# An adaptive-norm transformer pair on eight cores: the second tile's attention product ahead of the first tile's norm

## The chip, the cores and the metric

The kernel runs on all 8 cores of one Trainium2 chip. Each core computes the output rows of 512 of the 4096 tokens. The metric is device microseconds of the slowest core, lower is better.

## The reference, cut to what matters

The input is 4096 tokens of 256 features in fp32. The change touches the first part alone, four attention layers that each end in a feed-forward pair:

```python
for i in range(4):                               # LAYERS
    residual = x
    q, k, v = x @ Wq[i] + bq[i], x @ Wk[i] + bk[i], x @ Wv[i] + bv[i]
    Q, K = elu(q) + 1, elu(k) + 1
    KV, Ksum = sum_s(K * v), sum_s(K)
    V = Q * KV / (Q * Ksum + 1e-6)
    x = ln(gelu(gelu(V @ Wo[i] + bo[i])) + residual) * ln1_s[i] + ln1_b[i]
    residual = x
    x = ln(gelu(gelu(x @ W1[i] + b1[i]) @ W2[i] + b2[i]) + residual) * ln2_s[i] + ln2_b[i]
```

After it come a mixture of experts, a gated linear attention and a routed feed-forward layer, which the change leaves alone.

## The kernel before, in words

Activations lie with features on the 128 partitions (KC = 2 chunks) and tokens along the free axis. KV and Ksum need all tokens, so every core does layers 0 to 2 on all 4096 tokens, and layer 3's second half on its own window. A layer has three stages.

- **Projections** (`project`): keys, values and queries of nine tiles (`TILES`: 256 tokens, seven of 512, 256), summed into `tot` (L1000).
- **Prologue**: the last three queries (`fill`), then the attention part of tile 0.
- **Turns** (`turn(L, j)`): turn j does the feed-forward pair of tile j (FC = 8 steps of a first product, L121 to L126, and a second one, L887 to L891, which follows BEHIND = 3 steps later), and in gaps between its steps the attention part of tile j + 1, the values of tile j + 2 and the last norm of tile j - 1. Layer 3 has two tiles only (`WINDOW_TILES`: 320 and 512 tokens) and so turns 0 and 1.

Each fp32 product is three matmuls of high and low parts: high weights by high input (L121, L887), low weights by high input (L122, L888), high weights by low input (L126, L891). The low part of an activation is a subtraction on another engine.

The attention part of a tile is a chain over all engines. VectorE makes V in two halves, each a `denominator` (L1011) and a `quotient` (a reciprocal, L1017, and a product, L1019). ScalarE copies it to `v_h` (L693, `v_high`), GpSimd subtracts to `v_l` (L573, `v_low`). TensorE multiplies by Wo into PSUM banks 4 and 5 (`product_a`, 12 matmuls). ScalarE does two gelus (L701, L703, `gelus_a`). VectorE adds the residual (L1028, `sum_a`). TensorE transposes to token rows (L135, `tokens_a`). VectorE measures mean and variance (L211, L215, L218, `measure_a`), GpSimd raises to the power -0.5 (L230, `norm_a`), VectorE normalises (L223, `norm_a`), TensorE transposes back (L142, `channels_a`), ScalarE evacuates twice, to `x_h` (L709) and `x1` (L712, `evac_norm_a`), and VectorE subtracts to `x_l` (L1043, `rest_a`). Then the first products of that tile can start; each tile's first four matmuls need `x_h` alone, the rest `x_l`. The last norm (`tokens_b`, `measure_b`, `norm_b`, `channels_b`, banks 6 and 7, buffers `f2` and `yn_b`, which is `f2` seen by token rows) is alike. `ga` and `yn_a` are one buffer too.

The order is written out by hand, the same on each engine's in-order queue. `attention_steps(j)` gives the steps of turn j behind which TensorE does product, token transposes and transposes back; `last_norm_steps(j)` those of the last norm (and GpSimd's step for it); `values_in(L, j)` gives (tile, half, step) behind which ScalarE and GpSimd do `v_high` and `v_low`. The engines meet at semaphores only. `keep_busy` (L149) issues transposes of the identity whose result nobody reads. In turn 0 before the change, tile 1's product stands behind step 1, its token transposes behind step 3. VectorE's prologue does values (0,0), (0,1), (1,0), sum and measure of tile 0, denominator (1,1), norm of tile 0, quotient (1,1), then `rest_a`. SP's queue loads weights for the projections; it waits for none of the moved steps.

PE's prologue before:

```python
product_a(L, 0)
keep_busy(pe, ps, 6, ident, 9)
tokens_a(L, 0)
keep_busy(pe, ps, 6, ident, 20)
channels_a(L, 0)
keep_busy(pe, ps, 6, ident, 9)
```

Of the kernel before, what the change touches and what calls it, by code (L numbers as in the profile page):

```python
# [374 lines left out]
def layers(nc, m, io):  # L375

    ctx = ExitStack()
    with ctx:
# [124 lines left out]
        def attention_steps(j):  # L503

            return {0: (1, 3, 7), 1: (2, 5, 7)}.get(j, (0, 4, 6))

        def last_norm_steps(j):

            return (4, 9, 5) if j == END else (1, 6, 2)

        def values_in(L, j):

            n = len(tiles(L))
            steps = {0: [(2, 0, 3)], 1: [(2, 1, 1), (3, 0, 5), (3, 1, 7)]}.get(j, [(j + 2, 0, 3), (j + 2, 1, 7)])
            return [x for x in steps if x[0] < n]
# [30 lines left out]
        def _(pool):  # L546
# [32 lines left out]
            def prologue(L):  # L579
                v_low(L, 0, 0)  # L580
                v_low(L, 0, 1)
                norm_a(L, 0)
                v_low(L, 1, 0)
                v_low(L, 1, 1)

            def turn(L, j):
                v, attn, ffn, norm = parts(L, j)
                g, w = g_of(L, j), tiles(L)[ffn][1]
                for n in range(FC):
                    if n == last_norm_steps(j)[2] and norm is not None:  # L590
                        norm_b(L, norm)
                    if n == {0: 5, 1: 5}.get(j, 4) and attn is not None:
                        norm_a(L, attn)
                    pool.wait_ge(s["h_s"], g * FC + n + 1)
                    pool.tensor_tensor(h_l[:, n % R_HH, 0:w], hf[:, n % R_HF, 0:w], h_h[:, n % R_HH, 0:w].bitcast(F32), ALU.subtract).then_inc(s["h_l_s"], 1)  # L595
                    for t, c, after in values_in(L, j):
                        if n == after:
                            v_low(L, t, c)
# [13 lines left out]
        def _(act):  # L612
# [81 lines left out]

            def gelus_a(L, t):
                w, g = tiles(L)[t][1], g_of(L, t)

                wait(act, s["back_a"], g)
                for c in range(KC):
                    act.wait_ge(s["wo_mm"], KC * g + c + 1)  # L700
                    act.activation(ga[:, c, 0:w], ps[:, 4 + c, 0:w], ACT.Gelu_apprx_tanh, bias=vec(L, "bo", c)).then_inc(s["g1_s"], 1)  # L701
                act.wait_ge(s["g1_s"], KC * (g + 1))
                act.activation(ga[:, :, 0:w], ga[:, :, 0:w], ACT.Gelu_apprx_tanh).then_inc(s["g2_s"], 1)  # L703

            def evac_norm_a(L, t):
                w, r = tiles(L)[t][1], t % 2
                act.wait_ge(s["back_a"], g_of(L, t) + 1)
                for c in range(KC):
                    e = act.activation(x_h[:, r, c, 0:w], ps[:, 4 + c, 0:w], ACT.Identity, bias=vec(L, "ln1_b", c), scale=vec(L, "ln1_s", c))  # L709
                e.then_inc(s["xh_s"], 1)  # L710
                for c in range(KC):
                    act.activation(x1[:, r, c, 0:w], ps[:, 4 + c, 0:w], ACT.Identity, bias=vec(L, "ln1_b", c), scale=vec(L, "ln1_s", c)).then_inc(s["evac_a"], 1)  # L712

# [4 lines left out]
            def prologue(L):  # L718
# [10 lines left out]
                gelu_table()  # L729
                gelus_a(L, 0)  # L730
                if late:
                    positives(L, late[1])
                    positives(L, late[2])
                evac_norm_a(L, 0)
                v_high(L, 1, 0)
                v_high(L, 1, 1)

            def turn(L, j):
# [15 lines left out]
                for n in range(FC):  # L754
                    hidden(n)
                    if n == {0: 1, 1: 3}.get(j, 1) and attn is not None:
                        gelus_a(L, attn)
# [21 lines left out]
        def _(pe):  # L779
            def tokens_b(L, t):  # L780
# [46 lines left out]
            def product_a(L, t):  # L827
                g, w = g_of(L, t), tiles(L)[t][1]
                pe.wait_ge(s["v_h_s"], KC * (g + 1))

                wait(pe, s["evac_a"], KC * g)
                for c in range(KC):
                    products(pe, ps[:, 4 + c, 0:w], [(*wpair(W_O, k, D, c), v_h[:, k, 0:w], v_l[:, k, 0:w]) for k in range(KC)],
                             between=(lambda: pe.wait_ge(s["v_l_s"], KC * (g + 1))) if c == 0 else None).then_inc(s["wo_mm"], 1)

            def tokens_a(L, t):
                pe.wait_ge(s["y1_s"], g_of(L, t) + 1)
                to_tokens(pe, ps, 4, ga, tiles(L)[t][1], ident).then_inc(s["tr_a"], 1)
# [81 lines left out]
        def _(dve):  # L920
# [104 lines left out]
            def sum_a(L, t):  # L1025
                a, w = tiles(L)[t]
                dve.wait_ge(s["g2_s"], g_of(L, t) + 1)
                dve.tensor_tensor(ga[:, :, 0:w], ga[:, :, 0:w], xcur[:, :, a:a + w], ALU.add).then_inc(s["y1_s"], 1)  # L1028

            def measure_a(L, t):  # L1030
                g, w = g_of(L, t), tiles(L)[t][1]
                dve.wait_ge(s["tr_a"], g + 1)
                statistics(dve, ps, 4, w, s["st_a"], s["ag_a"], s["var_a"], g + 1, m.stats_a, m.mv_a, m.veps_a, 1e-6)

            def norm_a(L, t):
                dve.wait_ge(s["rs_a"], g_of(L, t) + 1)
                normalise(dve, ps, 4, tiles(L)[t][1], yn_a, m.mv_a, m.rstd_a).then_inc(s["nm_a"], 1)

# [1193 lines left out]
```

## Time and profile before

| what | value |
|---|---|
| three runs | 1657.82, 1555.47, 1661.45 us (median 1657.82) |
| the profiled execution | 1546.84 us |
| its span, slowest core | 1545.2 us (cores 1540.5 to 1545.2) |
| mean granted TensorE clock | 0.960 to 0.974 of full speed |
| busy: PE, DVE, ACT, POOL | 90%, 61%, 59%, 45% |
| HBM | 30 GB/s over the span |

The profile is of one execution on its slowest core. PE is TensorE's matmuls and PEld its weight loads, DVE is VectorE, ACT ScalarE, POOL GpSimd. Times are microseconds from the span's start. "PEclk" is the granted TensorE clock; 1.00 is 2.4 GHz and 0.50 is 1.2 GHz. In rows of time the bracket gives the idle time of that engine before the group and who ended it.

### The profile page before, as it was taken

The numbers are of one execution on the slowest core, as the hardware profiler recorded it, in microseconds if no ns is written. First come the engines' busy times: TensorE is split into PE (matmuls) and PEld (weight loads), VectorE is DVE, ScalarE is ACT, GpSimd is POOL, SyncE is SP. The second block draws the span as 40 slices with busy tenths as digits, with TensorE's granted clock in tenths as the row PEclk, the third lists the DMA queues.
The fourth block names the chain that finished last, engine by engine and source line by source line (L and its number), as shares of the span: only waits on it lengthen the run. The fifth ranks groups of instructions, "written<-read, shape, count | busy, mean of one in ns | idle before, by whom it ended". The sixth has DMA issues, their size and how long they took to land. (4 is left out here: it accounts for less than half of the span.)

```text
span 1545.2 us, 23323 instructions; the slowest of 8 cores (1540.5 to 1545.2 us)
## 1 busy us (share of the span) xinstructions
PE 1394.6 (90%) x7165; PEld 1166.9 (76%) x7165; DVE 946.7 (61%) x1760; ACT 909.9 (59%) x1486; POOL 702.5 (45%) x527
## 2 busy tenths in 40 slices
PE   6897999999987999998978999999788899986697
PEld 6776788888776888887767878887676887775575
DVE  6467688754667788645675887536743674845401
ACT  2785566665885656657865666657455676534111
POOL 2442456546424555545424556455343664305111
PEclk9998999999998999999999999999998999998799
DMA  7110000000110000000100000001401424040000
GB/s 213 55 62 1 1 1 1 1 1 1 50 34 1 1 1 1 1 1 15 52 18 1 1 1 1 1 1 28 130 6 42 130 91 109 20 140 1 1 1 14
DMA packets 15808, 47.56 MB, mean 31 GB/s; under 512 B 1204, under 2 KB 6716, under 8 KB 12872
## 3 DMA queue, kind: packets, MB, share of 16 engines
q1 hardware_dynamic: 15688, 46.07, 10.1%
q8 instruction: 62, 1.02, 0.3%
q14 instruction: 58, 0.48, 0.1%
HBM read 45.52 MB, written 0.55 MB: 30 GB/s over the span
## 5 line engine op out<-in xcount | busy, mean ns | idle before, releaser
L595 POOL TENSOR_TENSOR h_l<-hf,h_h 128x512 fp32r<-128x512 f32 (+2 forms) x232 | 280.8, 1219 | 218.9 <-ACT h_h L750 218.4
L121 PE MATMUL ps<-x_h,whi 128*128 128x512 f32 (+2 forms) x824 | 309.7, 381 | 13.4 <-ACT h_h L750 4.5
L747 ACT ACTIVATE hf<-ps,prm 128x512 f32<-128x512 f32 (+2 forms) x232 | 148.1, 639 | 279.1 <-PE ps L126 199.7
L122 PE MATMUL ps<-x_h,wlo 128*128 128x512 f32 (+2 forms) x824 | 300.4, 369 | 0.0
L126 PE MATMUL ps<-x_l,whi 128*128 128x512 f32 (+2 forms) x824 | 240.4, 373 | 25.4 <-DVE x_l L1043 19.4
L126 PEld LDWEIGHTS ps<-x_l,whi 128*128 128x128 f32 x824 | 149.4, 191 | 58.2 <-issue 32.0
L121 PEld LDWEIGHTS ps<-x_h,whi 128*128 128x128 f32 x824 | 157.1, 191 | 47.7 <-issue 22.9
L122 PEld LDWEIGHTS ps<-x_h,wlo 128*128 128x128 f32 x824 | 157.3, 191 | 23.4
L887 PE MATMUL ps<-h_h,whi 128*128 128x512 f32 (+2 forms) x464 | 170.1, 371 | 0.0
L888 PE MATMUL ps<-h_h,wlo 128*128 128x512 f32 (+2 forms) x464 | 168.5, 368 | 0.0
L1017 DVE RECIPROCAL V<-V 128x512 f32<-128x512 f32 (+2 forms) x50 | 146.0, 2921 | 5.2
L750 ACT ACTIVATE h_h<-ps,prm 128x512 fp32r<-128x512 f32 (+2 forms) x232 | 147.4, 635 | 0.0
L891 PE MATMUL ps<-h_l,whi 128*128 128x512 f32 (+2 forms) x464 | 133.6, 369 | 3.7 <-POOL h_l L595 3.7
L563 POOL TENSOR_TENSOR x_l<-xcur,x_h 128x1024 fp32r<-128x1024 f32 (+3 forms) x32 | 68.8, 2153 | 83.9 <-DVE x_h L934 83.9
L641 ACT ACTIVATE neg<-ps,nprm 128x512 f32<-128x512 f32 (+3 forms) x130 | 80.5, 642 | 43.3 <-PE ps L126 42.2
L573 POOL TENSOR_TENSOR v_l<-V,v_h 128x512 fp32r<-128x512 f32 (+2 forms) x50 | 61.2, 1227 | 96.5 <-ACT v_h L693 96.5
L887 PEld LDWEIGHTS ps<-h_h,whi 128*128 128x128 f32 x464 | 87.3, 188 | 15.9
L888 PEld LDWEIGHTS ps<-h_h,wlo 128*128 128x128 f32 x464 | 87.5, 189 | 15.1
L891 PEld LDWEIGHTS ps<-h_l,whi 128*128 128x128 f32 x464 | 83.6, 188 | 20.0 <-issue 4.3
L1043 DVE TENSOR_TENSOR x_l<-x,x_h 128x512 fp32r<-128x512 f32 (+2 forms) x58 | 44.0, 775 | 67.4 <-ACT x L712 67.3
L956 DVE SCALAR_TENSOR_TENSOR neg<-ps,neg 128x512 f32<-128x512 f32 (+3 forms) x72 | 42.6, 629 | 61.0 <-ACT neg L647 61.0
L230 POOL TENSOR_TENSOR rstd_a<-veps_a,minus_half 128x4 f32<-128x4 f32 (+2 forms) x37 | 36.0, 972 | 93.7 <-DVE veps_a L218 77.4
(330 smaller groups left out, 2972.8 us busy)
## 6 DMA issues: line engine op xcount, KB each, us to landing
xcur<-in_wmoe SPq DMA_DIRECT2D x9, 1024.0 KB, 6.3
stage_b<-in_wl SPq DMA_DIRECT2D x16, 320.0 KB, 3.1
wide<-in_wmoe SPq DMA_DIRECT2D x5, 1024.0 KB, 6.1
xt<-in_x SPq DMA_DIRECT2D x8, 512.0 KB, 7.5
stage_b<-in_wl SPq DMA_DIRECT2D x16, 256.0 KB, 2.8
xcur<-in_wf SPq DMA_DIRECT2D x4, 1024.0 KB, 11.4
wide<-in_wmod SPq DMA_DIRECT2D x2, 1536.0 KB, 13.7
stage_a<-in_wl SPq DMA_DIRECT2D x4, 768.0 KB, 5.4
```

Of the source, the lines that this page charges most:

```text
L121: pe.matmul(out, wh, mh, start=start and i == 0, stop=False)
L122: pe.matmul(out, wl, mh, start=False, stop=False)
L126: mm = pe.matmul(out, wh, ml, start=False, stop=stop and i == k - 1)
L563: pool.tensor_tensor(lo[:, :, 0:w], xcur[:, :, a:a + w], hi[:, :, 0:w].bitcast(F32), ALU.subtract).then_inc(s["xa_l_s"], 1)
L595: pool.tensor_tensor(h_l[:, n % R_HH, 0:w], hf[:, n % R_HF, 0:w], h_h[:, n % R_HH, 0:w].bitcast(F32), ALU.subtract).then_inc(s["h_l_s"], 1)
L641: act.activation(out[:, c, 0:w], ps[:, bank + c, 0:w], ACT.Relu, bias=vec(L, bias, c, nprm), scale=-1.0).then_inc(done, 1)
L747: act.activation(hf[:, n % R_HF, 0:w], ps[:, n % R_BANK, 0:w], ACT.Gelu_apprx_tanh, bias=vec(L, "b1", n))
L750: act.activation(h_h[:, n % R_HH, 0:w], ps[:, n % R_BANK, 0:w], ACT.Gelu_apprx_tanh, bias=vec(L, "b1", n)).then_inc(s["h_s"], 1)
L887: pe.matmul(ps[:, 2 + c, 0:w], wh, h_h[:, n % R_HH, 0:w], start=n == 0, stop=False)
L888: pe.matmul(ps[:, 2 + c, 0:w], wl, h_h[:, n % R_HH, 0:w], start=False, stop=False)
L891: mm = pe.matmul(ps[:, 2 + c, 0:w], weight(whi, W_2, n, D, c), h_l[:, n % R_HH, 0:w], start=False, stop=n == FC - 1)
L1017: dve.reciprocal(out, out).then_inc(s["rec_s"], 1)
```

## The change

Tile 1's V is made whole in the prologue, and its attention product, gelus and norm go through PSUM banks 6 and 7 and the buffers `f2` and `yn_b`, so that they need not wait for tile 0's norm in banks 4 and 5. In the prologue the product of tile 1 stands on TensorE between tile 0's token transposes and its transposes back; `keep_busy` counts go from 9, 20, 9 to 30, none, 9, the last ones in bank 3 behind a wait for the last late query's bank. On ScalarE `gelus_a` is split: tile 1's first gelu stands before tile 0's evacuation, its second one after it. Turn 0 then only sums, transposes and norms tile 1. The half (2,0) of tile 2's V is made around that norm (denominator before, quotient after), its `v_high` and `v_low` come behind step 7. In turn 1, VectorE does value (2,1) before `sum_b`, the product moves to step 3, the transposes back to step 8, tile 0's last norm to steps 3 and 7 with its VectorE part behind `sum_a`. `tokens_b` of tile 0 now waits for tile 1's evacuation, as it shares the banks.

```diff
         def attention_steps(j):
-            return {0: (1, 3, 7), 1: (2, 5, 7)}.get(j, (0, 4, 6))
+            return {0: (None, 2, 7), 1: (3, 5, 8)}.get(j, (0, 4, 6))
+        def bank_a(t):
+            return 6 if t == 1 else 4
+        def ga_of(t):
+            return f2 if t == 1 else ga
+        def rows_a(t):
+            return yn_b if t == 1 else yn_a
         def last_norm_steps(j):
-            return (4, 9, 5) if j == END else (1, 6, 2)
+            return {1: (3, 7, 5), END: (4, 9, 5)}.get(j, (1, 6, 2))
...
-            steps = {0: [(2, 0, 3)], 1: [(2, 1, 1), (3, 0, 5), (3, 1, 7)]}.get(j, [(j + 2, 0, 3), (j + 2, 1, 7)])
+            steps = {0: [(2, 0, 7)], 1: [(2, 1, 1), (3, 0, 5), (3, 1, 7)]}.get(j, [(j + 2, 0, 3), (j + 2, 1, 7)])
...
@@ gpsimd
             def prologue(L):
                 v_low(L, 0, 0)
                 v_low(L, 0, 1)
-                norm_a(L, 0)
                 v_low(L, 1, 0)
                 v_low(L, 1, 1)
+                norm_a(L, 0)
...
-                    if n == {0: 5, 1: 5}.get(j, 4) and attn is not None:
+                    if n == {0: 4, 1: 7}.get(j, 4) and attn is not None:
                         norm_a(L, attn)
...
@@ scalar
                 gelu_table()
                 gelus_a(L, 0)
+                v_high(L, 1, 0)
                 if late:
                     positives(L, late[1])
                     positives(L, late[2])
+                v_high(L, 1, 1)
+                first_gelu_a(L, 1)
                 evac_norm_a(L, 0)
-                v_high(L, 1, 0)
-                v_high(L, 1, 1)
+                second_gelu_a(L, 1)
...
-                    if n == {0: 1, 1: 3}.get(j, 1) and attn is not None:
+                    if j and n == {1: 4}.get(j, 1) and attn is not None:
                         gelus_a(L, attn)
...
@@ tensor, tokens_b
-                if t == 0 and fill(L):
-                    pe.wait_ge(*read_of(L, "q", fill(L)[0]))
+                if t == 0:
+                    pe.wait_ge(s["evac_a"], KC * (g_of(L, 1) + 1))
...
@@ tensor, prologue
                 product_a(L, 0)
-                keep_busy(pe, ps, 6, ident, 9)
+                keep_busy(pe, ps, 6, ident, 30)
                 tokens_a(L, 0)
-                keep_busy(pe, ps, 6, ident, 20)
+                product_a(L, 1)
                 channels_a(L, 0)
-                keep_busy(pe, ps, 6, ident, 9)
+                if fill(L):
+                    pe.wait_ge(*read_of(L, "q", fill(L)[2]))
+                keep_busy(pe, ps, 3, ident, 9)
...
@@ vector
                 value(L, 1, 0)
+                value(L, 1, 1)
                 sum_a(L, 0)
                 measure_a(L, 0)
-                denominator(L, 1, 1)
                 norm_a(L, 0)
-                quotient(L, 1, 1)
                 rest_a(L, 0)
...
                 if j == 0:
+                    sum_a(L, attn)
                     if v is not None:
-                        value(L, v, 0)
-                    sum_a(L, attn)
+                        denominator(L, v, 0)
                     measure_a(L, attn)
                     norm_a(L, attn)
+                    if v is not None:
+                        quotient(L, v, 0)
                     rest_a(L, attn)
                     return
-                sum_b(L, norm)
                 if j == 1 and attn is not None:
                     value(L, attn, 1)
-                if v is not None and j > 1:
+                sum_b(L, norm)
+                if v is not None:
                     value(L, v, 0)
                 measure_b(L, norm)
-                if j == 1:
-                    norm_b(L, norm)
-                    if v is not None:
-                        value(L, v, 0)
                 if attn is not None:
                     sum_a(L, attn)
-                if j > 1:
-                    norm_b(L, norm)
+                norm_b(L, norm)
```

## Rows read from the trace of the kernel before

**Rows 1.** The page, part 1: busy time, share, instructions, of each engine.

```profile
PE 1394.6 (90%) x7165; PEld 1166.9 (76%) x7165; DVE 946.7 (61%) x1760; ACT 909.9 (59%) x1486; POOL 702.5 (45%) x527
```

**Rows 2.** Stages in a table: start:end, length, each engine's busy time, TensorE clock, DMA.

```profile
140.67:162.48 21.81, 19.55 (x125) 17.70 (x125) 11.24 (x20) 12.97 (x26) 8.34 (x10) 0.87 0.00 1
162.48:195.04 32.56, 29.83 (x133) 23.66 (x133) 24.01 (x33) 18.18 (x30) 15.01 (x13) 0.95 0.00 2
473.15:494.32 21.17, 18.91 (x124) 17.27 (x125) 11.24 (x20) 12.98 (x26) 8.33 (x10) 0.90 0.00 1
494.32:526.54 32.22, 29.66 (x132) 23.57 (x133) 24.02 (x33) 18.17 (x30) 15.20 (x13) 0.95 0.00 1
804.69:825.50 20.81, 18.55 (x125) 16.91 (x125) 11.14 (x19) 12.98 (x26) 8.34 (x10) 0.92 0.01 1
825.50:857.92 32.42, 29.70 (x132) 23.70 (x133) 23.94 (x33) 18.18 (x30) 15.20 (x13) 0.95 0.00 1
1127.08:1150.36 23.28, 21.98 (x125) 20.29 (x125) 6.47 (x17) 13.42 (x25) 8.08 (x9) 0.88 0.01 2
```

**Rows 3.** VectorE in order of time, prologue of layer 0: start, length, line, operation, idle before.

```profile
126.62 0.75 DVE L1019 SCALAR_TENSOR_TENSOR x<-wide,tot,x 128x512 f32<-128x512 f32 x1
...
128.10 0.69 DVE L1028 TENSOR_TENSOR ga<-ga,xcur 128x512 f32<-128x512 f32 x1 [0.74 <-ACT ga L703]
...
131.43 0.48 DVE L1011 TENSOR_SCALAR x<-wide,tot 128x512 f32<-128x512 f32 x1
...
133.51 3.34 DVE L1017 RECIPROCAL x<-x 128x512 f32<-128x512 f32 x1
...
137.63 2.89 DVE L1043 TENSOR_TENSOR x_l<-x,x_h 128x256 fp32r<-128x256 f32 x2
```

**Rows 4.** TensorE in order of time, prologue of layer 0.

```profile
133.75 0.63 PE L142 MATMUL ps<-ident,ga 128*128 128x128 f32 x4 [0.19 <-DVE ga L223]
...
140.67 0.77 PE L126 MATMUL ps<-x_l,whi 128*128 128x256 f32 x2 [4.21 <-DVE x_l L1043]
```

**Rows 5.** The table again, three stretches of turns 0 and 1.

```profile
141.00:144.00 3.00, 3.00 (x12) 2.71 (x12) 2.98 (x1) 1.68 (x4) 0.93 (x2) 0.50 0.03 5
144.00:147.00 3.00, 3.00 (x9) 2.34 (x9) 1.13 (x2) 0.69 (x1) 0.53 (x1) 0.62 0.00 0
169.00:172.00 3.00, 2.84 (x8) 2.06 (x9) 1.97 (x3) 0.89 (x2) 2.83 (x3) 0.70 0.02 5
```

**Rows 6.** GpSimd in order of time, prologue of layer 0.

```profile
137.06 3.18 POOL L573 TENSOR_TENSOR v_l<-x,v_h 128x512 fp32r<-128x512 f32 x2 [4.57 <-ACT v_h L693]
```

**Rows 7.** TensorE and VectorE in order of time, turn 0 of layer 0.

```profile
150.61 1.06 PE L135 MATMUL ps<-ident,ga 128*128 128x128 f32 x8 [1.28 <-DVE ga L1028]
...
157.59 1.06 PE L142 MATMUL ps<-ident,ga 128*128 128x128 f32 x8 [0.22 <-DVE ga L223]
...
160.97 1.36 DVE L1043 TENSOR_TENSOR x_l<-x,x_h 128x512 fp32r<-128x512 f32 x2 [3.53 <-ACT x L712]
```

**Rows 8.** ScalarE in order of time, prologue and turn 0 of layer 0.

```profile
134.47 1.02 ACT L709 ACTIVATE x_h<-ps,prm 128x256 fp32r<-128x256 f32 x2 [4.59 <-PE ps L142]
...
148.08 1.06 ACT L703 ACTIVATE ga<-ga 128x1024 f32<-128x1024 f32 x1
```

**Rows 9.** TensorE in order of time, turn 1 of layer 0.

```profile
168.98 0.47 PE L121 MATMUL ps<-v_h,whi 128*128 128x512 f32 x1 [2.57 <-ACT v_h L693]
```

**Rows 10.** VectorE, then TensorE in order of time, prologues of layers 1 to 3.

```profile
461.08 0.69 DVE L1028 TENSOR_TENSOR ga<-ga,xcur 128x512 f32<-128x512 f32 x1 [0.98 <-ACT ga L703]
...
792.61 0.69 DVE L1028 TENSOR_TENSOR ga<-ga,xcur 128x512 f32<-128x512 f32 x1 [1.00 <-ACT ga L703]
...
1113.54 0.83 DVE L1028 TENSOR_TENSOR ga<-ga,xcur 128x640 f32<-128x640 f32 x1
...
1120.02 0.89 PE L142 MATMUL ps<-ident,ga 128*128 128x128 f32 x6 [2.48 <-DVE ga L223]
...
1127.08 0.87 PE L126 MATMUL ps<-x_l,whi 128*128 128x320 f32 x2 [3.97 <-DVE x_l L1043]
```

More of the change, by code:

```diff
@@ L693, in v_high, with first_gelu_a, second_gelu_a, gelus_a @@
                 act.activation(v_h[:, c, 0:w], room_of_v(v)[:, c, 0:w], ACT.Identity).then_inc(s["v_h_s"], 1)
-            def gelus_a(L, t):
+            def first_gelu_a(L, t):
                 w, g = tiles(L)[t][1], g_of(L, t)
-                wait(act, s["back_a"], g)
+                if t != 1:
+                    wait(act, s["back_a"], g)
                 for c in range(KC):
                     act.wait_ge(s["wo_mm"], KC * g + c + 1)
-                    act.activation(ga[:, c, 0:w], ps[:, 4 + c, 0:w], ACT.Gelu_apprx_tanh, bias=vec(L, "bo", c)).then_inc(s["g1_s"], 1)
+                    act.activation(ga_of(t)[:, c, 0:w], ps[:, bank_a(t) + c, 0:w], ACT.Gelu_apprx_tanh, bias=vec(L, "bo", c)).then_inc(s["g1_s"], 1)
+            def second_gelu_a(L, t):
+                w, g = tiles(L)[t][1], g_of(L, t)
                 act.wait_ge(s["g1_s"], KC * (g + 1))
-                act.activation(ga[:, :, 0:w], ga[:, :, 0:w], ACT.Gelu_apprx_tanh).then_inc(s["g2_s"], 1)
+                act.activation(ga_of(t)[:, :, 0:w], ga_of(t)[:, :, 0:w], ACT.Gelu_apprx_tanh).then_inc(s["g2_s"], 1)
+            def gelus_a(L, t):
+                first_gelu_a(L, t)
+                second_gelu_a(L, t)
             def evac_norm_a(L, t):
@@ L708, in evac_norm_a @@
                 for c in range(KC):
-                    e = act.activation(x_h[:, r, c, 0:w], ps[:, 4 + c, 0:w], ACT.Identity, bias=vec(L, "ln1_b", c), scale=vec(L, "ln1_s", c))
+                    e = act.activation(x_h[:, r, c, 0:w], ps[:, bank_a(t) + c, 0:w], ACT.Identity, bias=vec(L, "ln1_b", c), scale=vec(L, "ln1_s", c))
                 e.then_inc(s["xh_s"], 1)
                 for c in range(KC):
-                    act.activation(x1[:, r, c, 0:w], ps[:, 4 + c, 0:w], ACT.Identity, bias=vec(L, "ln1_b", c), scale=vec(L, "ln1_s", c)).then_inc(s["evac_a"], 1)
+                    act.activation(x1[:, r, c, 0:w], ps[:, bank_a(t) + c, 0:w], ACT.Identity, bias=vec(L, "ln1_b", c), scale=vec(L, "ln1_s", c)).then_inc(s["evac_a"], 1)
             def gelu_table():
@@ L829, in product_a @@
                 pe.wait_ge(s["v_h_s"], KC * (g + 1))
-                wait(pe, s["evac_a"], KC * g)
+                if t != 1:
+                    wait(pe, s["evac_a"], KC * g)
                 for c in range(KC):
-                    products(pe, ps[:, 4 + c, 0:w], [(*wpair(W_O, k, D, c), v_h[:, k, 0:w], v_l[:, k, 0:w]) for k in range(KC)],
+                    products(pe, ps[:, bank_a(t) + c, 0:w], [(*wpair(W_O, k, D, c), v_h[:, k, 0:w], v_l[:, k, 0:w]) for k in range(KC)],
                              between=(lambda: pe.wait_ge(s["v_l_s"], KC * (g + 1))) if c == 0 else None).then_inc(s["wo_mm"], 1)
@@ L837, in tokens_a @@
                 pe.wait_ge(s["y1_s"], g_of(L, t) + 1)
-                to_tokens(pe, ps, 4, ga, tiles(L)[t][1], ident).then_inc(s["tr_a"], 1)
+                to_tokens(pe, ps, bank_a(t), ga_of(t), tiles(L)[t][1], ident).then_inc(s["tr_a"], 1)
             def channels_a(L, t):
                 pe.wait_ge(s["nm_a"], g_of(L, t) + 1)
-                to_channels(pe, ps, 4, yn_a, tiles(L)[t][1], ident).then_inc(s["back_a"], 1)
+                to_channels(pe, ps, bank_a(t), rows_a(t), tiles(L)[t][1], ident).then_inc(s["back_a"], 1)
             def prologue(L):
@@ L1027, in sum_a @@
                 dve.wait_ge(s["g2_s"], g_of(L, t) + 1)
-                dve.tensor_tensor(ga[:, :, 0:w], ga[:, :, 0:w], xcur[:, :, a:a + w], ALU.add).then_inc(s["y1_s"], 1)
+                dve.tensor_tensor(ga_of(t)[:, :, 0:w], ga_of(t)[:, :, 0:w], xcur[:, :, a:a + w], ALU.add).then_inc(s["y1_s"], 1)
             def measure_a(L, t):
@@ L1032, in measure_a @@
                 dve.wait_ge(s["tr_a"], g + 1)
-                statistics(dve, ps, 4, w, s["st_a"], s["ag_a"], s["var_a"], g + 1, m.stats_a, m.mv_a, m.veps_a, 1e-6)
+                statistics(dve, ps, bank_a(t), w, s["st_a"], s["ag_a"], s["var_a"], g + 1, m.stats_a, m.mv_a, m.veps_a, 1e-6)
             def norm_a(L, t):
                 dve.wait_ge(s["rs_a"], g_of(L, t) + 1)
-                normalise(dve, ps, 4, tiles(L)[t][1], yn_a, m.mv_a, m.rstd_a).then_inc(s["nm_a"], 1)
+                normalise(dve, ps, bank_a(t), tiles(L)[t][1], rows_a(t), m.mv_a, m.rstd_a).then_inc(s["nm_a"], 1)
             def rest_a(L, t):
```

## The prediction, made blind

> **What bounds the kernel now.** I read the busy times first. TensorE has work for 90% of the span, VectorE for 61% [rows 1], so a change on the other engines pays only where TensorE stands still or runs slowly. A table by stage shows where that is. In layer 0, turn 0 lasts 21.81 us at a mean granted clock of 0.87, and turn 1 lasts 32.56 us at 0.95; layers 1 and 2 repeat this (21.17 and 20.81; 32.22 and 32.42), and in layer 3 turn 0 takes 23.28 us at 0.88 [rows 2]. I cut each stage where TensorE resumes after waiting for x_l, the low part of the tile's input, since that wait is the hinge. Then I read VectorE and TensorE in order of time in layer 0. In the prologue, the norm of tile 0 has the four transposes back at 133.75, yet TensorE waits 4.21 us for x_l and resumes only at 140.67 [rows 4]: VectorE first does a 3.34 us reciprocal and a product for tile 1's second value, and then the two x_l subtractions take 2.89 us together [rows 3], while GpSimd is busy with v_l for 3.18 us [rows 6]. After that gap the granted clock is 0.50, which is 1.2 GHz, from 141 to 144 and 0.62 from 144 to 147 [rows 5], just where tile 1's attention product (12 matmuls of 512 columns) sits in turn 0. Two more waits follow: 1.28 us for the sum of tile 1 at 150.61 [rows 7] and 2.57 us for v_h of tile 2 at 168.98 in turn 1 [rows 9].
>
> **The prologue, layer 0.** All four value halves now come before sum_a(0). VectorE's product for value (1,0) starts at 126.62 and lasts 0.75; the fourth value is one denominator (0.48), one reciprocal (3.34) and one product (0.75), with about 0.2 between them, 4.7 in all [rows 3]. So sum_a(0) starts at 132.0 and not at 128.10: 3.9 later. In the old order, sum start to the transposes back was 133.75 - 128.10 = 5.65 [rows 3, 4], of which about 0.4 is the slow clock of that stretch; I take 5.2, as layer 1 shows more directly (sum at 461.08 [rows 10]; the same chain). The transposes back start at 137.2. From there x_h (two, 1.02) starts after 0.72 and x1, as long, follows [rows 8], so x1 ends at 139.85. VectorE now has nothing between norm and x_l and GpSimd is idle. Two subtractions of 256 columns took 2.89 beside GpSimd, two of 512 took 1.36 without it [rows 3, 7]; I take 0.9 for two of 256, the second behind x1's last part. TensorE resumes at 140.4, against 140.67 before. The 3.9 us that were put in front are thus paid by the 4 that stood between norm and x_l. Bounds: 139.9 (no latency) and 142.4 (subtractions as long as before).
>
> Tile 1's product goes beside this. Its last v_h comes at 132.75, its v_l by 134.2, so its 12 matmuls run from 133.4 to 136.3 at about 0.235 each (a step below, 12 matmuls of half the columns, takes 1.43), ahead of the transposes at 137.2. At 1.2 GHz, as in the 0.50 stretch where TensorE was busy throughout [rows 5], each takes twice that and it would end at 138.5, 1.3 too late. The 30 ident transposes that replace 9 cost nothing: VectorE works on the value meanwhile. In layer 0 that stretch ran slowly, so they last until about 132.6, and the gap is 0.2 us.
>
> **The prologues of layers 1 to 3.** Sums started at 461.08, 792.61 and 1113.54 [rows 10]; they now wait for value (1,1), until 464.75, 796.3 and 1118.2. By the same 8.4 us from sum to resumption, layer 1 resumes at 473.15 and layer 2 at 804.7, exactly as before [rows 2]. In layer 3, whose first tile has 320 columns, sum to transposes was 6.5, and evacuation 3.7 more: it resumes at 1128.4 against 1127.08 [rows 10], 1.3 later.
>
> **Turn 0.** Of TensorE's work it loses tile 1's product. The second gelu of tile 1 (1.06 [rows 8]) now stands on ScalarE after x1 and ahead of the first hidden pair: it ends at 140.8. The first step's matmuls end at 140.75, so the pair is late by under 0.1. VectorE's sum of tile 1 (1.23) ends at 142.15. Steps 1 and 2 end at 142.55 (a 0.5 us wait for the first h_h among them), and the transposes of tile 1 follow with no wait. From there, 157.59 - 150.61, less the 0.22 wait, was 6.76 for eight transposes and four steps [rows 7], so a step is 1.43; five steps now follow the transposes (they moved from step 3 to 2), 0.82 + 5 x 1.43, and the transposes back start at 150.5. The norm is there by 149.5 (before, the transposes back waited only 0.22 for it, 6.9 after the token transposes began [rows 7]) and costs nothing. From the transposes back to the resumption in turn 1 it was 162.48 - 157.59 = 4.89 [rows 2, 7]: x_h, x1 and x_l of 512 columns, 1.36 for the last. So turn 1 resumes at 155.4. The value of tile 2 is not in that path: its quotient (4.1) fits between norm and x_l, ending at 153.9, with x1's first part at 153.75. Turn 0 takes 15.0 us. Against 21.81, 21.17 and 20.81 that saves 6.8, 6.2 and 5.8. In layer 3 a step of 320 columns is 1.43 x 320/256 = 1.79 or a little less; by the same walk turn 0 takes 17.0 and saves 6.3.
>
> A price hides here. v_low(2,0) on GpSimd now starts at 155.15, as the second x_l part ends. The rows show 2.89 against 1.36 for such neighbours [rows 3, 7]; were the overlap full, x_l would take 2 us more in each of three layers, and the sum would lose 6. I take 0, since the overlap by the walk is 0.2 us. The Trainium skill, page "Advanced Engine Details and Errata", section "VectorE Performance Modes", says that VectorE's second SBUF port is shared with GpSimd, so that two-port instructions and GpSimd's block each other; by this rule too only the time of overlap is paid.
>
> **Turn 1, layer 0.** VectorE does value (2,1) first, 155.3 to 160.05; its v_h is there at 160.8 and its v_l at 162.2. TensorE reaches step 3 (the product's new place) at 159.05 and, after first product 3, second product 0 and four transposes of tile 0, stands at 162.2 with both parts ready: the 2.57 and the slow 12 matmuls after it (a clock of 0.70 [rows 5], some 2 us) go. The sum of tile 2 now waits for gelus placed after hidden 4 (the second 1.06 [rows 8], the two first ones together about the same), until 170.4, so the token transposes at step 5 wait 1.15. GpSimd takes the deviation after h_l 6, at 176.9; the norm ends at 179.9, ahead of step 8. Then value (3,1), 4.7, and x_l, 1.3, bring VectorE to 185.8, while TensorE is through at 183.7 and its four first matmuls at 184.6: it waits 1.3. Turn 1 takes 155.4 to 185.95 = 30.55 and saves 2.0; in layers 1 and 2, from 32.22 and 32.42, 1.7 and 1.9 [rows 2]. In layer 3 turn 1 has no third tile; only norms move by a step, 0. Later turns run the same order: nothing else moves.
>
> **The sum.** Layer 0: 0.3 + 6.8 + 2.0 = 9.1. Layer 1: 6.2 + 1.7 = 7.9. Layer 2: 5.8 + 1.9 = 7.7. Layer 3: 6.3 - 1.3 = 5.0. Together 29.7. Off goes a clock term. In layers 1 to 3 the 30 transposes end 2.1 to 3.9 us before the sum is there, and before 168.98 a wait of 2.57 was followed by 0.70 [rows 5, 9]. If tile 1's product runs at 1.2 GHz, the transposes back come 0.5 to 1.6 late. I take 0.9 in each of three layers, 2.7 (ends 0 and 15, the latter with the slow stretch reaching into turn 0 in each layer). That leaves 27.0. The profiled execution took 1546.84 (span 1545.2), so I predict 1520 us, 1.7% less. The median of the runs shown, 1657.82, lies 7% above that execution and a third run at 1555.47 near it; the sum stands for executions like the profiled one.
>
> The Trainium skill, page "TensorE: Matmul & The Clock Gate", Part 1, says that "the default state is throttled, and activity releases the throttle". Taken strictly, each of the new gaps would cost a slow stretch, the end of 15 and so the small-gain rival below; the trace has both (a wait of 4.21 with 0.50 after it [rows 4, 5]; and 2.48 before 1120.02, where six transposes still took 0.89 [rows 10]).
>
> **Rivals.**
> Faster by over 2% (under 1516; chance 0.30). The clock term is zero (1517), and the waits that I left in turn 1 (1.15 and 1.3 in each of three layers) shrink by half, 3.7: 1513. For it: the steps were walked with every latency. Against it: walks miss waits more often than they invent them.
> Small gain (1528 to 1547; 0.16). The clock falls after the gaps around tile 1's product, costing about 2.4 for it and 1.3 in turn 0 in every layer: 29.7 - 15 gives 1532. VectorE's longer line in turn 1 would act alike: were its sum_a(2) one step (2.8) later, the end of turn 1 goes with it, 8.4 in three layers: 1528.
> Slower than before (0.04). TensorE's clock stays at 1.2 GHz through the whole of turn 0, since its small steps keep waiting on ScalarE: 11.3 us of matmuls double, 45 in four layers, less 29.7: 1562. It decides from 7.5 us of slow work more per layer. Over 2% (1578) needs 4 us of turn 1 too. Against it: in the old turn 0 the clock was back by 147 [rows 5, 7].
> The forecast itself (1516 to 1528) has 0.50. Two per cent, 31 us, is about what a measurement of this kernel can tell from no change. So faster 0.30, within 0.67, slower 0.03; the range is 1506 to 1538.
>
> **What would show it.** Right: TensorE resumes near 140.4 with no 4 us wait, and tile 1's product lies before tile 0's transposes back; turn 0 is 15 us long and turn 1 30.5, in all three wide layers; VectorE has no value between norm and x_l of tile 0. Wrong: a granted clock near 0.5 in turn 0, a wait for v_l at step 3 of turn 1, an x_l pair of over 2 us in turn 1, or later turns that are longer than before.

## The result and the profile after

The changed kernel's profiled execution took 1522.21 us, against 1546.84 before: 24.6 us less. Over the runs the ratio to the kernel before is 0.9831, with a 95% interval from 0.9803 to 0.9859; the forecast was 1520 us, which is 0.983 of the profiled execution before. In some runs the cores of one die got a lower clock and the time was several per cent longer, so that the medians over all runs (1522.18 and 1606.64) do not compare, and the ratios here leave such runs out. A later measurement of the same kernel gave 0.9844 (0.9831 to 0.9857).

The page's first part, of the changed kernel, shows that the work is the same and TensorE's busy time is 9 us shorter (before: [rows 1]):

```profile
PE 1385.3 (91%) x7169; PEld 1157.4 (76%) x7169; DVE 937.6 (62%) x1760; ACT 909.4 (60%) x1486; POOL 697.8 (46%) x527
```

The same seven stages in a table (start:end, length, busy times of PE, PEld, DVE, ACT, POOL, granted clock, DMA). They are cut again where TensorE resumes behind x_l. This trace's slowest core is core 5, before it was core 1, and the rows up to the balance below are of core 5:

```profile
143.08:158.30 15.22, 14.09 (x113) 13.41 (x113) 11.34 (x20) 10.62 (x24) 7.37 (x10) 1.00 0.00 1
158.30:189.30 31.00, 28.69 (x133) 22.28 (x133) 23.30 (x33) 18.22 (x31) 15.77 (x14) 1.00 0.00 1
468.80:484.05 15.25, 14.06 (x112) 13.38 (x113) 11.33 (x20) 10.61 (x24) 7.30 (x10) 1.00 0.01 2
484.05:515.05 31.00, 28.68 (x132) 22.23 (x133) 23.42 (x33) 18.23 (x31) 15.78 (x14) 1.00 0.00 1
793.14:808.69 15.55, 14.10 (x113) 13.43 (x113) 11.34 (x20) 10.62 (x24) 7.12 (x10) 1.00 0.01 2
808.69:839.69 31.00, 28.70 (x133) 22.22 (x133) 23.30 (x33) 18.23 (x31) 15.76 (x14) 1.00 0.00 1
1110.20:1127.48 17.28, 16.66 (x112) 15.91 (x113) 6.46 (x16) 11.36 (x23) 7.96 (x9) 1.00 0.01 1
```

Each of the seven clocks is now 1.00, where [rows 2] had 0.87 to 0.95. Turn 0 lasts 15.22, 15.25 and 15.55 us, turn 1 31.00 in all three wide layers, and turn 0 of layer 3 17.28. VectorE in order of time in the prologue of layer 0 (start, length, line, operation, idle before) has the reciprocal of value (1,1) ahead of the sum and nothing between the norm and x_l:

```profile
129.87 3.35 DVE L1040 RECIPROCAL x<-x 128x512 f32<-128x512 f32 x1
...
134.00 0.68 DVE L1051 TENSOR_TENSOR ga<-ga,xcur 128x512 f32<-128x512 f32 x1
...
142.05 0.89 DVE L1066 TENSOR_TENSOR x_l<-x,x_h 128x256 fp32r<-128x256 f32 x2 [3.13 <-ACT x L730]
```

The sum starts at 134.00. `tot` came at 118.79 here and at 116.78 in the trace before, so 134.00 is 132.0 on the old axis, as predicted, and 3.9 later than in [rows 3]. The pair of x_l takes 0.89 instead of 2.89. TensorE in the same stretch:

```profile
128.00 3.44 PE L149 MATMUL ps<-ident 128*128 128x128 f32 x30
...
134.83 0.63 PE L135 MATMUL ps<-ident,ga 128*128 128x128 f32 x4 [3.39 <-DVE ga L1051]
...
139.64 0.60 PE L142 MATMUL ps<-ident,ga 128*128 128x128 f32 x4
...
143.08 0.48 PE L126 MATMUL ps<-x_l,whi 128*128 128x256 f32 x2 [0.62 <-DVE x_l L1066]
```

The 30 ident transposes were through in 3.44 us on this core, so TensorE stood still for 3.39, and tile 1's product, which follows the four token transposes, ran slowly, as the table's line for 135 to 138 shows (clock 0.57). The transposes back start at 139.64 without a wait of their own, about 0.6 later than the norm would have let them (on core 0 they start 1.14 behind the norm's start, here 1.71), and turn 0 resumes at 143.08 behind a wait of 0.62, where [rows 4] had 4.21.

```profile
135.00:138.00 3.00, 3.00 (x11) 2.43 (x10) 1.25 (x6) 0.00 (x0) 2.01 (x2) 0.57 0.00 0
```

In turn 1, TensorE's waits for the sum of tile 2 and for x_l of tile 2 are where the prediction put them (1.15 and 1.3):

```profile
174.95 1.07 PE L135 MATMUL ps<-ident,ga 128*128 128x128 f32 x8 [1.02 <-DVE ga L1051]
...
189.30 0.70 PE L126 MATMUL ps<-x_l,whi 128*128 128x512 f32 x2 [1.12 <-DVE x_l L1066]
```

VectorE in turns 0 and 1 shows where the overlap fell that I had priced at 0: x_l of tile 1 keeps its 1.36, and it is the denominator behind it, beside GpSimd's v_low(2,0) (158.01 to 159.30), that grows from 0.48 to 1.52. The third row is the wait of 3.03 us for GpSimd's deviation in turn 1, of which more below:

```profile
156.79 1.36 DVE L1066 TENSOR_TENSOR x_l<-x,x_h 128x512 fp32r<-128x512 f32 x2 [0.43 <-ACT x L730]
...
158.07 1.52 DVE L1034 TENSOR_SCALAR V<-wide,tot 128x512 f32<-128x512 f32 x1
...
181.34 1.90 DVE L223 TENSOR_SCALAR ga<-ps,mv_a,rstd_a 128x256 f32<-128x256 f32 x4 [3.03 <-POOL rstd_a L230]
```

The trace holds all cores, and for the balance I use core 0, on which tile 1's product was on time in all three wide layers of the changed kernel. This is core 0 of the kernel before, turns 0 and 1 of layer 0:

```profile
142.40:163.19 20.79, 18.54 (x124) 16.89 (x125) 11.25 (x20) 12.95 (x26) 8.33 (x10) 0.92 0.00 1
163.19:195.40 32.21, 29.64 (x132) 23.66 (x133) 24.00 (x33) 18.15 (x30) 15.15 (x13) 0.95 0.01 2
```

Turn 0 was 20.79 us there, not the 21.81 that core 1 shows in [rows 2]. On core 0 a layer, from one `tot` to the next, went from 330.78 to 324.04 (layer 0), 331.02 to 324.27 (layer 1) and 320.82 to 313.97 (layer 2), 6.7 to 6.9 us less each; in layer 3, `tot` to turn 1's resumption went from 48.54 to 43.80. That adds up to 25.1 us. The same sum over the slowest cores, core 1 before and core 5 after, is 24.9 us, and their spans differ by 24.5 (1545.2 and 1520.7).

One more stretch differs, and the prediction has no term for it. In layer 0 of the changed kernel the time from x_l of tile 2 to the next `tot`, the later turns and the projections, is 255.7 us on core 0 and 257.3 on core 5 (before: 255.8 on both). TensorE's clock at the end of the last turn is the difference: these are the 12 us from 244 us behind `tot` on, in the table for core 0 and then for core 5:

```profile
363.24:375.24 12.00, 10.31 (x86) 9.94 (x85) 6.24 (x16) 4.92 (x12) 8.23 (x10) 1.00 0.01 1
362.79:374.79 12.00, 10.31 (x72) 9.96 (x71) 4.76 (x11) 4.38 (x11) 7.35 (x8) 0.86 0.01 1
```

Layer 0 has these 1.3 to 1.6 us on five of the eight cores, four of them cores on which tile 1's product ran slowly; core 3 has both in layer 2. None of the cores has them in the kernel before.

### The profile page after: what moved, and what is told of

Same layout as the page of the kernel before. It is cut to its first block and busy times, and to the rows that moved or that the text cites. A ratio compares the mean times of both kernels' runs of the same rounds, so it can differ in the third digit from the quotient of the medians.

```text
span 1520.7 us, 23327 instructions; the slowest of 8 cores (1514.2 to 1520.7 us)
## 1 busy us (share of the span) xinstructions
PE 1385.3 (91%) x7169; PEld 1157.4 (76%) x7169; DVE 937.6 (62%) x1760; ACT 909.4 (60%) x1486; POOL 697.8 (46%) x527
## 3 DMA queue, kind: packets, MB, share of 16 engines
q8 instruction: 62, 1.02, 0.3%
## 5 line engine op out<-in xcount | busy, mean ns | idle before, releaser
L1066 DVE TENSOR_TENSOR x_l<-x,x_h 128x512 fp32r<-128x512 f32 (+2 forms) x58 | 35.9, 630 | 70.5 <-ACT x L730 70.3
L230 POOL TENSOR_TENSOR rstd_b<-veps_b,minus_half 128x4 f32<-128x4 f32 (+2 forms) x36 | 46.6, 1294 | 65.7 <-DVE veps_b L218 43.4
```

## The experiments

In all tables "A" is the time from `tot` to the start of x_l of tile 1 on VectorE (prologue and turn 0), "B" from there to x_l of tile 2 (turn 1) and "layer" from `tot` of layer 0 to `tot` of layer 1, all of core 0. "Three layers" is from `tot` of layer 0 to `tot` of layer 3, the mean of the eight cores of the profiled execution. Ratios are to the kernel before.

| kernel | A | B | layer | three layers | ratio (95%) |
|---|---|---|---|---|---|
| before | 42.69 | 32.30 | 330.78 | 983.0 | 1 |
| changed | 37.32 | 31.05 | 324.04 | 964.1 | 0.9831 (0.9803 to 0.9859) |
| x1, value ahead only | 42.76 | 32.29 | 330.78 | 982.9 | 0.9997 (0.9971 to 1.0023) |
| x2, old turn 1 | 37.99 | 33.13 | 326.85 | 971.0 | 0.9913 (0.9872 to 0.9953) |
| x3, no ident transposes | 38.42 | 31.08 | 326.87 | 971.2 | 0.9878 (0.985 to 0.9906) |
| x4, 50 of them | 37.38 | 31.09 | 324.21 | 963.0 | 0.9857 (0.981 to 0.9904) |
| y1, product in turn 0 | 41.86 | 31.00 | 328.49 | 978.8 | 0.996 (0.9946 to 0.9975) |
| y2, gelus behind 3 | 37.98 | 29.89 | 323.51 | 961.1 | 0.9832 (0.9815 to 0.9849) |
| y3, deviation at 6 | 37.32 | 29.84 | 324.86 | 964.5 | 0.9844 (0.9827 to 0.9862) |
| y4, both and 50 | 37.31 | 28.65 | 322.46 | 960.6 | 0.9864 (0.9818 to 0.9909) |
| z1, changed again | 37.38 | 31.09 | 324.33 | 964.4 | 0.9844 (0.9831 to 0.9857) |
| z2, gelus and 50 | 37.39 | 29.88 | 323.05 | 960.9 | 0.9822 (0.9809 to 0.9834) |

**x1: was the 4.2 us wait the loss?** The kernel before with VectorE's order alone.

```diff
                 value(L, 1, 0)
+                value(L, 1, 1)
                 sum_a(L, 0)
                 measure_a(L, 0)
-                denominator(L, 1, 1)
                 norm_a(L, 0)
-                quotient(L, 1, 1)
```

> The kernel before with one part of the change: VectorE makes value (1,1) whole ahead of sum_a(0) in the prologue, and nothing else moves; tile 1's product stays in turn 0. My theory (the 4.2 us wait for x_l is only swapped for a later sum, and the gain is the product leaving turn 0): turn 0 resumes 23.4 to 23.8 us after tot, as before, turn 0 keeps 20.8 us, or loses up to 1.3 us by a clock that no long gap throttles; 0 to 5 us faster in all (ratio 0.997 to 1.000). Rival (the wait of 4.2 us in each layer was itself the loss): turn 0 resumes about 4 us sooner in each layer, 16 us faster (ratio 0.990).

No gain: 0.9997. TensorE in order of time on core 0 shows why. The wait for x_l has gone from 4.21 to 0.62, and the wait for the sum ahead of the token transposes has grown from 1.78 to 5.68. Behind it the granted clock is 0.50 up to 138.00, and the four transposes take 1.08 instead of 0.63. Turn 0 resumes 24.11 after `tot` (141.94 - 117.83), 0.7 later than before on that core and 0.3 above the expected range, and lasts 20.16 instead of 20.79:

```profile
133.86 1.08 PE L135 MATMUL ps<-ident,ga 128*128 128x128 f32 x4 [5.68 <-DVE ga L1028]
...
141.94 0.48 PE L126 MATMUL ps<-x_l,whi 128*128 128x256 f32 x2 [0.62 <-DVE x_l L1043]
```

The rival falls: taking away a wait of 4 us in four layers brought nothing. The same VectorE work now stands in front of the same chain.

**y1: was it the product?** The changed kernel with tile 1's product and gelus back in turn 0; values, banks and turn 1 stay new.

```diff
-            return {0: (None, 2, 7), 1: (3, 5, 8)}.get(j, (0, 4, 6))
+            return {0: (1, 3, 7), 1: (3, 5, 8)}.get(j, (0, 4, 6))
...
-                    if n == {0: 4, 1: 7}.get(j, 4) and attn is not None:
+                    if n == {0: 5, 1: 7}.get(j, 4) and attn is not None:
...
-                first_gelu_a(L, 1)
                 evac_norm_a(L, 0)
-                second_gelu_a(L, 1)
...
-                    if j and n == {1: 4}.get(j, 1) and attn is not None:
+                    if n == {1: 4}.get(j, 1) and attn is not None:
...
-                product_a(L, 1)
+                keep_busy(pe, ps, 6, ident, 20)
```

> The changed kernel with one thing undone: tile 1's attention product and gelus are back in turn 0 (step 1; token transposes behind step 3), 20 ident transposes stand where the product was; value order, banks, buffers and turn 1 stay new. My theory (the gain of turn 0 is the product's time and the two waits that hang on it): turn 0 goes from 15.2 to between 19.3 and 20.5 us in the wide layers, 4 to 5 us more in each of the four layers, 16 to 20 us slower than the changed kernel, about 1540. Rival (what paid was taking the value of tile 2 off the path of turn 0 and the new order of VectorE): turn 0 stays under 18 us and less than half of the gain is lost.

Its median was 1539.69, its ratio 0.996: three quarters of the gain are gone, as expected (about 1540). Turn 0 on core 0 runs from 142.93 to 162.60, 19.67 us against 15.22, and the wait of 1.28 for the sum of tile 1 is back, with the same length as in [rows 7]:

```profile
142.93 0.47 PE L126 MATMUL ps<-x_l,whi 128*128 128x256 f32 x2 [0.61 <-DVE x_l L1064]
...
150.32 1.06 PE L135 MATMUL ps<-ident,f 128*128 128x128 f32 x8 [1.28 <-DVE f L1049]
...
162.60 0.70 PE L126 MATMUL ps<-x_l,whi 128*128 128x512 f32 x2 [1.17 <-DVE x_l L1064]
```

So 4.5 us of turn 0 are the 12 matmuls at full clock (2.8, the estimate of the prediction), that wait (1.3) and small ones. The other 1.1 of the 5.6 that core 0's turn 0 lost is not the product: y1 has 19.67 where the kernel before had 20.79. The clock of turn 0 is 1.00 in x1 and in y1 and was 0.92 before, and x1, with the old order of VectorE in turn 0, has 20.16; so some 0.6 goes with the clock and 0.5 with that order. y1 puts steps, gelus and deviation back together with the product; it doesn't part the product's time from the places of the steps behind it.

**x2: the order of turn 1.** The changed kernel with turn 1 as it was.

```diff
-            return {0: (None, 2, 7), 1: (3, 5, 8)}.get(j, (0, 4, 6))
+            return {0: (None, 2, 7), 1: (2, 5, 7)}.get(j, (0, 4, 6))
...
-            return {1: (3, 7, 5), END: (4, 9, 5)}.get(j, (1, 6, 2))
+            return {END: (4, 9, 5)}.get(j, (1, 6, 2))
...
-                    if n == {0: 4, 1: 7}.get(j, 4) and attn is not None:
+                    if n == {0: 4, 1: 5}.get(j, 4) and attn is not None:
...
-                    if j and n == {1: 4}.get(j, 1) and attn is not None:
+                    if j and n == {1: 3}.get(j, 1) and attn is not None:
...
+                sum_b(L, norm)
                 if j == 1 and attn is not None:
                     value(L, attn, 1)
-                sum_b(L, norm)
-                if v is not None:
+                if v is not None and j > 1:
                     value(L, v, 0)
                 measure_b(L, norm)
+                if j == 1:
+                    norm_b(L, norm)
+                    if v is not None:
+                        value(L, v, 0)
...
-                norm_b(L, norm)
+                if j > 1:
+                    norm_b(L, norm)
```

> The changed kernel with turn 1 in its old order on every engine (steps 2, 5, 7 and 1, 6; gelus behind 3; deviation at 5; sum_b first). My theory (turn 1's reorder is a small part of its own): turn 0 stays at 15.2 us, turn 1 goes from 31.0 back to about 32.3, so 4 us slower than the changed kernel, ratio to the kernel before about 0.986. Rival (the new turn 1 order is needed to keep the gain of turn 0, since VectorE is late with value (2,1)): turn 1 is 3 us or more longer in each wide layer, 9 us or more slower, ratio about 0.990 or above.

Between the two theories. Turn 0 keeps its gain, but turn 1 (B) is 33.13, longer than both the new 31.05 and the 32.30 of the kernel before. TensorE now waits 3.35 us for v_h of tile 2, where [rows 9] had 2.57:

```profile
164.62 0.47 PE L121 MATMUL ps<-v_h,whi 128*128 128x512 f32 x1 [3.35 <-ACT v_h L703]
```

So the two parts are not independent: with a shorter turn 0 the old order costs 2.1 to 2.4 us per wide layer on core 0, not 1.3 (3.0 to 3.2 on core 3, 0.9 in layer 2 of cores 4 and 5). The whole was 1529.57 in the median and 1526.20 in the profiled execution, 4 to 7 us above the changed kernel. By its ratio of 0.9913 the rival's mark of 0.990 is reached, but the interval is wide (0.9872 to 0.9953).

**x3 and x4: the clock.** The changed kernel with none and with 50 of the ident transposes ahead of tile 0's token transposes.

```diff
-                keep_busy(pe, ps, 6, ident, 30)
```

> The changed kernel without the 30 ident transposes in the prologue, so TensorE stands still for some 6.8 us ahead of tile 0's token transposes. Clock theory (my clock term): tile 1's product runs at 1.2 GHz in every layer and its transposes back come 0.4 to 1 us late, and the first steps of turn 0 may be slow as well: turn 0 resumes 24.3 to 25.5 after tot in each wide layer, 3 to 8 us slower than the changed kernel. Rival (the granted clock is not set by this gap): no difference within 1 us.

```diff
-                keep_busy(pe, ps, 6, ident, 30)
+                keep_busy(pe, ps, 6, ident, 50)
```

> The changed kernel with 50 instead of 30 ident transposes, which at 2.4 GHz last 5.7 of the 6.8 us. Clock theory: the product of tile 1 runs at 2.4 GHz on every core, turn 0 resumes 23.6 after tot in layer 0 on all cores (the profile of the changed kernel has 24.3 to 24.5 on some), 0 to 2 us faster than the changed kernel. Rival (they are in the way): where the clock is low during them they last up to 10 us and delay the token transposes by up to 3 us per layer, 3 to 9 us slower.

Without them TensorE stands still for 6.64 us, and the table's line behind it has a clock of 0.50:

```profile
135.04 1.09 PE L135 MATMUL ps<-ident,ga 128*128 128x128 f32 x4 [6.64 <-DVE ga L1050]
```

```profile
134.00:138.00 4.00, 2.96 (x9) 2.57 (x10) 2.07 (x7) 0.63 (x1) 1.50 (x2) 0.50 0.00 0
```

Turn 0 resumes 24.73, 25.14 and 25.40 after `tot` in the three wide layers of core 0, against 23.61, 23.66 and 23.66, and it does so on all eight cores (24.35 or later everywhere). Turn 0 itself does not become longer (15.2 to 15.5). The median is 1528.63, 6.4 us above. The clock theory holds, and its price at the resumption is 1.1 to 1.7 us a layer on core 0. The layers are longer by more, 2.8, 2.9 and 3.5 us on that core: all eight cores now have the low clock at the end of the last turn as well, in all three layers. With 50, every core resumes at 23.6 to 23.8 in every wide layer; in the changed kernel layer 0 of cores 1, 2, 5 and 6 has 24.3 to 24.5. In time, 50 makes no difference that these runs tell (profiled executions of 1521.89 and 1522.21; medians of 1525.44 and 1522.18; the interval of x4 is wide and includes the changed kernel's). The low clock at the end of the last turn stays on core 4 in layer 0 and on cores 3 and 6 in layer 2, where it costs 1.2 to 1.3 us, although the product was on time there.

**y2, y3 and y4: the waits left in turn 1.** Three edits of turn 1 alone (y4 has both and 50 transposes).

```diff
-                    if j and n == {1: 4}.get(j, 1) and attn is not None:
+                    if j and n == {1: 3}.get(j, 1) and attn is not None:
```

> The changed kernel with the gelus of the attention part in turn 1 behind step 3 instead of 4. The wait of 1.0 us at the token transposes of tile 2 goes. My theory: deviation and norm are bound by GpSimd's place behind h_l 6, which moves with TensorE, so the whole turn is 1.0 us shorter: 30.0 instead of 31.0 us, 3 us faster than the changed kernel (three layers). Rival (the gelus in front of hidden 4 delay h_h 4 and the second products, or the end of turn 1 is set by VectorE alone): 0 to 1 us in all.

```diff
-                    if n == {0: 4, 1: 7}.get(j, 4) and attn is not None:
+                    if n == {0: 4, 1: 6}.get(j, 4) and attn is not None:
```

> The changed kernel with GpSimd's deviation for tile 2's norm in turn 1 ahead of h_l 6 instead of ahead of h_l 7. VectorE waits 3.03 us for it in the changed kernel's trace, and then value (3,1) and x_l run late by 1.12 us. My theory (VectorE's chain sets the end of turn 1): the norm comes some 1.7 us sooner, x_l's wait at the start of turn 2 goes from 1.12 to about 0.1, turn 1 is 1.0 us shorter, 3 us faster than the changed kernel in all. Rival (the wait moves to h_l 6, which the second product 6 needs): no difference within 1 us.

> The changed kernel with gelus behind step 3 and the deviation ahead of h_l 6 in turn 1, and 50 ident transposes in the prologue. If both edits of turn 1 count and are independent: turn 1 lasts 29.0 instead of 31.0, 6 us in three layers, and the product of tile 1 at full clock gives 0 to 1 us: 6 to 7 us faster than the changed kernel, about 1515.5, ratio to the kernel before 0.979. Rival (the two waits hide each other, only the longer counts): 3 to 4 us, 1518.5.

Inside turn 1 each did what it should: B is 29.89 and 29.84 instead of 31.05, and 28.65 with both, so they add up. In y3 TensorE resumes in turn 2 with no wait for x_l at all:

```profile
185.66 0.70 PE L126 MATMUL ps<-x_l,whi 128*128 128x512 f32 x2
```

The gelus' place keeps its gain: three layers take 961.1 us against 964.1 and 964.4 in the two traces of the changed kernel, 3.0 to 3.3 us less. Its median was 1520.58, 1.6 us less and between the two theories. The deviation's place does not: three layers take 964.5, the median was 1521.43, and its rival was right. On core 0, turn 2 gives back 0.75 of the 1.2 (28.23 us from x_l of tile 2 to x_l of tile 3, against 27.48). The rest of layer 0's 324.86 against 324.04 is the low clock at the end of the last turn, which this core had in y3 (0.86, as on core 5 above) and not in the changed kernel. Which wait of turn 2 takes the 0.75 was not followed up. y4 is 3.5 to 3.7 us shorter than the changed kernel over three layers, but runs of 1516.95, 1520.64 and 1528.40 and a ratio of 0.9864 (0.9818 to 0.9909) support neither of its two theories.

**z1 and z2: beside one another.** The changed kernel again, and y2's edit with 50 transposes.

> The changed kernel as it is, beside the next one on the same chip. Both theories: ratio to the kernel before 0.983 to 0.985; turn 0 15.2 us, turn 1 31.0 us on each core, and tile 1's product slow in some layers of some cores (0.7 to 0.9 us each time).

> The changed kernel with the gelus in turn 1 behind step 3 and 50 ident transposes in the prologue. My theory (the one edit of turn 1 that was kept by the later turns, plus the product at full clock): 1.1 us less per wide layer and 0 to 1 us for the clock, 3 to 4.5 us faster than the changed kernel, ratio to the kernel before about 0.981. Rival (later turns give this back as they did for the deviation's place): within 1 us of the changed kernel.

z1 had 1522.33 and 0.9844 (0.9831 to 0.9857), z2 1518.26 and 0.9822 (0.9809 to 0.9834). z2 is 4.1 us below z1 in the medians, as expected, though the two intervals still touch. Over three layers it is 3.4 us shorter (960.9 against 964.4), and y2 alone is 3.3 shorter, so the gelus' place accounts for nearly all of it. It has the lowest median of the study.

## What of the prediction held, and which of its steps failed

The direction, the time (1520 against 1522.2) and the class (within 2%) came out as forecast. So did the mechanism: the delay of 3.9 us in front of the sum is paid by the work taken from between norm and x_l (x1: no gain, no loss), and what remains is mostly the product's time and the waits around it (y1). But the total was closer than its terms were. The sum before the clock term was 29.7, and the measured balance is 25. This is the sum by its parts; gains are positive, and the times are taken from `tot` and x_l on VectorE, as in A and B:

| part | predicted | core 0 | slowest cores (1 before, 5 after) |
|---|---|---|---|
| prologue and turn 0, layers 0 to 2 | 19.1 | 16.3 | 17.5 |
| turn 1, layers 0 to 2 | 5.6 | 3.9 | 4.2 |
| later turns and projections, layers 0 to 2 | 0 | 0.2 | -1.4 |
| layer 3 | 5.0 | 4.7 | 4.6 |
| clock term | -2.7 | in the rows above | in the rows above |
| sum | 27.0 | 25.1 | 24.9 |

- **Turn 0: the terms of 6.8, 6.2 and 5.8 were too large.** In layer 0 it was 5.6 on core 0 and 6.6 on the slowest cores. The new turn was near (15.0 against 15.2 to 15.55). The old one was not typical: I read it off core 1, where tile 1's product was slow for longer, 21.81 us in [rows 2] against 20.79 on core 0. Layers 1 and 2 of that same row group, 21.17 and 20.81, should have warned me. The 0.3 that I took for an earlier resumption was of the same kind: on core 0 it is 23.41 before and 23.61 after.
- **Turn 1: mis-sized by 0.45 a layer.** Predicted 30.55, measured 31.00 in three layers, 1.4 in all. The waits were 1.02 and 1.12, near the 1.15 and 1.3. The overlap with v_low(2,0), which I had priced on x_l, fell on the denominator of value (2,1), 1.52 instead of 0.48, but it isn't the loss: TensorE starts tile 2's product at 165.19, 0.1 later than predicted once its later resumption is counted, and the rows show no wait for v_h there. The sum is 0.3 late by the same count, the norm 0.4 and x_l 0.45. No run parts these, and the cause of the 0.45 stays open.
- **The clock term: the wrong places, and one place left out.** I took 0.9 us in each of layers 1 to 3. On core 5 it came in layer 0 (resumption 24.29 after `tot` and not 23.6), where I had called the gap 0.2 us because the transposes would run slowly; they ran fast and the gap was 3.39. In layer 1 of this core the transposes took 3.98, the gap was the predicted 2.1 (2.09), and tile 1's product behind it was on time all the same, as it was in layers 1 and 2 of seven of the eight cores (core 3 resumes at 24.59 in layer 2). In layer 3 the gap of 3.82 did slow the product, but the norm came later still (a wait of 0.33 was left behind the product), so it cost nothing. I had taken the low clock of one core's trace for the kernel's. "Later turns run the same order: nothing else moves" failed too: their order stayed, but in layer 0 of core 5 the clock fell at the end of the last turn, and with it 1.4 us of the gain.
- **Layer 3: right.** 5.0 predicted, 4.7 measured on core 0, a resumption of 26.5 to 27.1 against 25.2, of the predicted 1.3 later.
- **The gain over 2% and the slower case** did not come. A slow stretch behind each new gap, with turn 0 slow as well, was priced at 15 us. With no ident transposes at all (x3) the low clock costs 6.4 us, and turn 0 stays at full clock, so that end of the range was too far out. The Trainium skill, "TensorE: Matmul & The Clock Gate", Part 1, says that the clock is throttled by default and that activity releases it. The trace agrees that it falls behind a gap (0.57 behind 3.39 us), but not behind each, as the strict reading for the 15 us had it: gaps of 2.09 and 2.12 us had 1.00 behind them.

So terms too large by 4.6 met a clock term of 2.7 that on core 0 was not there, and on the slowest core came as 0.7 and 1.4 in places where I had none. That the total is only 2 us off is in part luck. Without the clock term the forecast would have been 1517 (1546.84 - 29.7).

## What to carry to other kernels

A wait that one reads as "TensorE sat 4 us for x_l" is worth nothing if the work that caused it only moves to the other side of the same chain; what pays is to fill the wait with matmuls that stood elsewhere on TensorE's path, and to undo just that move is the test. A trace of eight cores is eight samples of the throttled clock: read the stage's length on several cores before the difference of one is put into a sum. And a gain inside a turn counts only once the time from one layer's mark to the next has moved, on all cores and not on one: two edits each took 1.2 us out of turn 1, and only one kept it.

## What the runs showed of the hardware that was not expected

- A float32 tensor_scalar of 128x512 on VectorE took 0.48 us alone and 1.52 us beside a subtraction on GpSimd (158.07, above). The Trainium skill, "Advanced Engine Details and Errata", "VectorE Performance Modes", says that the second port is shared and the two block each other; the trace agrees. Which instruction pays is the one that happens to overlap: here the denominator, in [rows 3] the pair of x_l (2.89 beside v_l, 0.89 above without it).
- How long TensorE stands still ahead of tile 1's product depends on whether the work just before ran fast. On core 5 the 30 ident transposes took 3.44 us in layer 0, the gap was 3.39, and the clock behind it 0.57. In layer 1 of the same core the matmuls ahead of them (the last pair 0.63, where it is 0.40 on the other) and the transposes ran slowly, and the gap was only 2.09. TensorE in order of time, and the stretch behind the gap:

```profile
454.75 0.63 PE L126 MATMUL ps<-v_l,whi 128*128 128x256 f32 x2
455.18 3.98 PE L149 MATMUL ps<-ident 128*128 128x128 f32 x30
461.25 0.63 PE L135 MATMUL ps<-ident,ga 128*128 128x128 f32 x4 [2.09 <-DVE ga L1051]
```

```profile
461.25:464.30 3.05, 3.01 (x14) 2.27 (x15) 1.18 (x5) 0.69 (x2) 1.97 (x2) 1.00 0.00 0
```

The granted clock behind that gap was 1.00 (core 0, layer 0, has 2.12 and also 1.00). So on this core the slow transposes left a short gap and the product ran at full clock, and the fast ones left a long gap and it did not. The kept traces bear this out for this place: with 30 ident transposes (the changed kernel twice, x2, y2, y3; three wide layers, eight cores, 120 gaps) the resumption was on time behind 66 gaps of 1.72 to 2.28 us and late behind 54 gaps of 2.26 to 3.46. With 50 of them (x4) no gap in the wide layers was over 1.26, and all 24 were on time. After 6.64 us (x3) the clock was 0.50, and turn 0 resumed late on every core and in every layer. This holds for this place alone: in the kernel before, a gap of 1.96 us ahead of layer 3's prologue had 0.50 behind it on core 1:

```profile
1102.30 1.09 PE L149 MATMUL ps<-ident 128*128 128x128 f32 x4 [1.96 <-DVE tot L1000]
```

```profile
1102.30:1105.30 3.00, 3.00 (x14) 3.00 (x15) 2.79 (x3) 0.00 (x0) 0.00 (x0) 0.50 0.69 159
```

- A product that was late by 0.7 us often cost 2.2. In the two traces of the changed kernel a late product in a wide layer was followed by the low clock at the end of the last turn in 11 of 12 cases; one such end came without a late product. x4 and z2 have such ends with every product on time. What brings the clock down at that end was not tried.
